# Three bias additions of a four-layer graph kernel, moved from GpSimd passes into TensorE's accumulation

### What does this kernel compute?

```python
# third layer, each of two rounds
hr = h @ wr.T + b_r
ctx = (attn * upper) @ hl + diag_a[..., None] * hs + (attn * lower) @ hr
# second and fourth layer, at their end
return out @ Wo.T + bo
...
x = _layernorm(x + _L1_gnn_ref(x, adj, adj, ...), axis=-1)
x = _layernorm(x + _L2_gnn_ref(x, adj, ...), axis=-1)
x = _layernorm(x + _L3_gnn_ref(x, adj, ...), axis=-1)
```

### Which lines change?

Four biases are loaded into two rows each (rows 32q and 32q+1 of one 128-row f16 tile), the high part of the 64-fold bias in the first and the rest in the second. A second f16 tile holds, for each bias, a 128x128 block with ones in these two rows and zeros elsewhere. `row_projection` opens the accumulation of each half with one matmul of these two, so that the bias is in PSUM with the product. The GpSimd passes `bias` and `xb`, their semaphores and the four 128-row broadcast loads of these vectors are gone.

```diff
+BIASES = ("L2_br0", "L2_br1", "L1_bo", "L3_bo")
...
 WALK = """                       (steps --L1:xb, ---L3:xb, --L2:hr0.bias, --L2:hr1.bias taken out)
...
+        bias_rows = sb("bias_rows", [P, D], F16)
+        bias_ones = sb("bias_ones", [P, len(BIASES), P], F16)
+        first_rows = sb("first_rows", [P, 2])
...
+                    if n == 3:
+                        sp.wait_ge(bias_cleared, len(BIASES))
+                        for q, name in enumerate(BIASES):
+                            sp.dma_start(bias_f32[32 * q:32 * q + 2, :],
+                                         vectors[name].unsqueeze(0).to_broadcast([2, D])).then_inc(bias_loaded, 16)
...
-            def row_projection(tile, weight, ht, full, turn):
+            def row_projection(tile, weight, ht, full, turn, bias=None):
...
                 if not turn.from_on(1):
                     pe.wait_ge(weight_split, w + 1)
+                    if bias is not None:
+                        pe.wait_ge(bias_ready, 1)
                 for g in range(2):
+                    if bias is not None:
+                        pe.matmul(tile[:, g * 512:g * 512 + D], bias_ones[:, BIASES.index(bias), :], bias_rows[:, :],
+                                  start=True, stop=False)
                     nodes = slice(g * P, (g + 1) * P)
                     split_products(tile[:, g * 512:g * 512 + D],
                                    [lambda k, h=h: h[:, k, nodes] for h in ht],
-                                   [lambda k, m=m: m[:, w, k, :] for m in (w_hi, w_lo)], full if g else None)
+                                   [lambda k, m=m: m[:, w, k, :] for m in (w_hi, w_lo)], full if g else None,
+                                   opens=bias is None)
...
-                    tile_free(kind, job, turn, "X" + l, "hl" + l)
+                    tile_free(kind, job, turn, "X" + l, "hl" + l, "hr" + l)
...
-                    pe.wait_ge(g_biased.sem, g_biased.at(kind, "hr" + l, turn))
...
-                    row_projection(tile, f"L2_{base[1]}{l}", g_ht, full, turn)
+                    row_projection(tile, f"L2_{base[1]}{l}", g_ht, full, turn,
+                                   f"L2_br{l}" if base == "hr" else None)
...
-                    row_projection(tile, f"{kind}_o", (t_hi, t_lo), full, turn)
+                    row_projection(tile, f"{kind}_o", (t_hi, t_lo), full, turn, f"{kind}_bo")
...
+                    if n + 4 == len(WEIGHTS):
+                        act.wait_ge(bias_loaded, 16 * len(BIASES))
+                        act.activation(bias_hi, bias_f32, ACT.Copy, scale=WSCALE).then_inc(bias_split, 1)
...
+            dve.memset(bias_f32, 0.0)
+            dve.memset(first_rows[:, 0:1], 0.0)
+            dve.memset(first_rows[:, 1:2], 1.0)
+            dve.memset(bias_ones[:, :, :], 0.0)
...
-                    dve.wait_ge(a_xb[kind].sem, a_xb[kind].at(kind, "x", turn))
...
-                elif part == "bias":
-                    pool.wait_ge(ps.reader(kind, job), ps.read_by["S"].at(kind, job, turn))
-                    pool.tensor_tensor(h_r[:, :, :], h_r[:, :, :], both_graphs(rows[f"L2_br{l}"]), ALU.add)\
-                        .then_inc(g_biased.sem, 1)
...
-                    pool.wait_ge(*filled(kind, "I", turn))
-                    pool.tensor_tensor(x_in[kind][:, :, :], x_in[kind][:, :, :], both_graphs(rows[f"{kind}_bo"]),
-                                       ALU.add).then_inc(a_xb[kind].sem, 1)
```

More of the change, by code:

```diff
@@ L96 @@
     --L1:X1.lo -L0:U0.add --L1:X0.lo ----L3:store --L1:S3.max ---L2:F.norm -L0:U0.exp --L1:S2 --L1:V.lo --L2:load
-    ---L3:I ---L3:load -L0:U0.adj -L0:H0.out --L1:S2.add ---L3:I.hi ---L3:I.lo --L1:P0 --L1:xb -L0:C0 --L1:S3.exp
+    ---L3:I ---L3:load -L0:U0.adj -L0:H0.out --L1:S2.add ---L3:I.hi ---L3:I.lo --L1:P0 -L0:C0 --L1:S3.exp
     --L1:S2.max -L0:C0.ctx --L1:S2.exp ---L3:Q ---L3:Q.hi --L1:P0.out --L1:X3 -L0:C0.stats -L0:C0.root --L1:X2
@@ L103 @@
     ---L3:S1.add --L1:Y.shift ---L3:S0 --L1:Y.norm -L0:H1 -L0:U1.mask --L2:I ---L3:S2 -L0:U1.add -L0:U1.exp
-    ---L3:S1.max -L0:H1.out -L0:U1.adj --L2:I.hi ---L3:S1.exp ---L3:xb ---L3:S0.add -L0:C1 ---L3:S0.max --L2:I.lo
+    ---L3:S1.max -L0:H1.out -L0:U1.adj --L2:I.hi ---L3:S1.exp ---L3:S0.add -L0:C1 ---L3:S0.max --L2:I.lo
     --L2:S0 -L0:C1.ctx -L0:C1.stats --L2:hr0 --L2:S0.max ---L3:X1 ---L3:V.lo ---L3:S0.exp --L2:S0.exp -L0:C1.center
     --L2:hl0 -L0:C1.root ---L3:X1.hi -L0:C1.apply -L0:F.res ---L3:X1.lo --L2:hr0.out ---L3:X0 --L2:hs0 -L0:F.stats
-    --L2:S0.delta --L2:hr0.bias ---L3:S2.add ---L3:S3 -L0:F.root --L2:hl0.out -L0:F.shift ---L3:X0.hi ---L3:X0.lo
+    --L2:S0.delta ---L3:S2.add ---L3:S3 -L0:F.root --L2:hl0.out -L0:F.shift ---L3:X0.hi ---L3:X0.lo
     --L2:X0 -L0:F.norm ---L3:P0 --L2:hs0.out -L1:I --L2:X0.mask ---L3:S2.max ---L3:S3.add -L1:I.hi -L1:I.lo
@@ L113 @@
     L0:I.hi -L1:K.stack_hi L0:I.lo -L1:Q.stack_lo --L2:hr1 -L1:K.stack_lo --L2:hl1 ---L3:T.hi ---L3:T.lo
-    --L2:hl1.out --L2:X1 --L2:hr1.out ---L3:Y --L2:hr1.bias ---L3:Y.res --L2:hs1 --L2:X1.mask ---L3:Y.stats
+    --L2:hl1.out --L2:X1 --L2:hr1.out ---L3:Y ---L3:Y.res --L2:hs1 --L2:X1.mask ---L3:Y.stats
     --L2:hs1.out ---L3:Y.root -L1:S1 -L1:S1.add -L1:S1.max ---L3:Y.shift --L2:C1 -L1:S0 L0:mL0 --L2:C1.ctx
@@ L239, in graph_stack_kernel @@
         rows = {n: sb(f"row_{n}", [P, D]) for n in (
-            "L0_b0", "L0_b1", "L0_a", "L0_c", "L1_bv", "L1_bo", "L2_bl0", "L2_bs0", "L2_br0",
-            "L2_bl1", "L2_bs1", "L2_br1", "L2_a", "L2_c", "L3_bv", "L3_bo")}
+            "L0_b0", "L0_b1", "L0_a", "L0_c", "L1_bv", "L2_bl0", "L2_bs0",
+            "L2_bl1", "L2_bs1", "L2_a", "L2_c", "L3_bv")}
+        bias_rows = sb("bias_rows", [P, D], F16)
+        bias_ones = sb("bias_ones", [P, len(BIASES), P], F16)
+        first_rows = sb("first_rows", [P, 2])
         cols = {n: sb(f"col_{n}", [P, C]) for n in ("L0_a", "L0_c", "L2_a", "L2_c")}
@@ L284, in graph_stack_kernel @@
         h_s = sb("h_s", [P, 2, D])
+        bias_f32 = h_r[:, 0, :]
+        bias_hi = h_s[:, 0, :].bitcast(F16)[:, 0:D]
         G["L0"]["t32"] = m_all[:, 0:2, :].rearrange("p s f -> p (s f)").bitcast(F32).rearrange("p (c t) -> p c t", c=C)
@@ L342, in graph_stack_kernel @@
         vector_link = sem("vector_link")
+        bias_cleared = sem("bias_cleared")
+        bias_loaded = sem("bias_loaded")
+        bias_split = sem("bias_split")
+        bias_ready = sem("bias_ready")
         ps = Tiles(sem("ps_full"), {"V": sem("ps_read_vector"), "S": sem("ps_read_scalar")}, psum)
@@ L373, in graph_stack_kernel @@
         g_negmax = signal("g_negmax", {"L2": {"0": "S0.max", "1": "S1.max"}})
-        g_biased = signal("g_biased", {"L2": parts("bias", "hr0", "hr1")})
         g_var = of_each(g_kinds, "var", {"C0": "C0.stats", "C1": "C1.stats", "F": "F.stats"})
@@ L390, in graph_stack_kernel @@
         a_exp = of_each(a_kinds, "exp", {b: f"S{b}.exp" for b in "0123"})
-        a_xb = of_each(a_kinds, "xb", {"x": "xb"})
         a_var = of_each(a_kinds, "var", {"x": "Y.stats"})
@@ L543, in _, with split_products @@
         def _(pe):
-            def split_products(tile, stationary, moving, last):
+            def split_products(tile, stationary, moving, last, opens=True):
                 (a_hi_, a_lo_), (b_hi_, b_lo_) = stationary, moving
@@ L548, in split_products @@
                     for n, (a, b) in enumerate(((a_hi_, b_hi_), (a_hi_, b_lo_), (a_lo_, b_hi_))):
-                        mm = pe.matmul(tile, a(k), b(k), start=(k == 0 and n == 0), stop=(k == C - 1 and n == 2))
+                        mm = pe.matmul(tile, a(k), b(k), start=(opens and k == 0 and n == 0),
+                                       stop=(k == C - 1 and n == 2))
                 if last is not None:
@@ L901, in _ @@
             dve.memset(G["L0"]["h_l"][:, :, :], 1.0).then_inc(ones_ready, 1)
+            dve.memset(bias_f32, 0.0)
+            dve.memset(first_rows[:, 0:1], 0.0)
+            dve.memset(first_rows[:, 1:2], 1.0)
+            dve.memset(bias_ones[:, :, :], 0.0)
+            dve.drain()
+            for q in range(len(BIASES)):
+                dve.memset(first_rows[32 * q:32 * q + 1, 0:1], 1.0)
+                dve.memset(first_rows[32 * q:32 * q + 1, 1:2], 0.0)
+                dve.memset(bias_ones[32 * q:32 * q + 2, q, :], 1.0).then_inc(bias_cleared, 1)
+            dve.drain()
             dve.memset(v_hi[:, :, :, :], 1.0).then_inc(ones_ready, 1)
@@ L931, in do @@
                        .then_inc(weight_split, 1)
+                    if n + 4 == len(WEIGHTS):
+                        dve.wait_ge(bias_split, 1)
+                        dve.scalar_tensor_tensor(bias_f32, bias_f32, WSCALE, bias_hi, ALU.mult, ALU.subtract)\
+                           .then_inc(bias_split, 1)
+                        dve.wait_ge(bias_split, 2)
+                        dve.tensor_scalar(bias_f32, bias_f32, first_rows[:, 1:2], None, ALU.mult).then_inc(bias_split, 1)
+                        dve.wait_ge(bias_split, 3)
```

(8 more changed lines are left out.)

### What does the profiler show before the change?

The page is one execution under the profiler, slowest core; times in us unless marked ns, Lnnn a source line. Parts: engine busy times, 40 slices in busy tenths (PEclk is TensorE's granted clock), DMA queues, the critical chain, the costliest instruction groups (busy, mean ns, idle before and its releaser), DMA issues.

```text
span 3184.3 us, 68143 instructions
## 1 busy us (share of the span) xinstructions
PE 2968.3 (93%) x27392; PEld 2264.6 (71%) x27392; DVE 2483.9 (78%) x5398; ACT 1642.2 (52%) x3413; POOL 674.3 (21%) x654
## 2 busy tenths in 40 slices
PE   4699999999999999999999999999999999999874
PEld 3467777777777777777777777777777777777653
DVE  5478788778878877887887887887788788778753
ACT  4345555555456555545655555555555565555432
POOL 1122122212212221212222121222122122212110
PEclk7799999999999999999999999999999999999976
DMA  7111111111111111111111111111111111111100
GB/s 198 27 36 41 41 45 37 48 44 38 44 41 42 39 44 49 36 46 41 40 41 44 46 36 49 37 37 47 44 40 42 41 43 37 44 49 37 37 16 27
DMA packets 244154, 141.05 MB, mean 44 GB/s; under 512 B 29312, under 2 KB 243840, under 8 KB 243840
## 3 DMA queue, kind: packets, MB, share of 16 engines
q1 hardware_dynamic: 243840, 136.70, 16.6%
HBM read 48.50 MB, written 12.58 MB: 19 GB/s over the span
## 4 chain that ended last, share of the span: by engine, by line
PE 75%; DVE 15%; ACT 5%; issue 3%; DVEq 1%; SPq 1%; POOL 0%; DMA 0%; POOLq 0%; ACTq 0%
PE ps L549 55%; PE ps L677 5%; PE ps L726 4%; PE ps L580 4%; PE ps L718 2%; DVE pt_lo L1150 2%; PE ps L666 1%; ACT h_s L827 1%; DVE L_h_l L1015 1%; DVE L_h_l L980 1%; DVE L_h_l L1000 1%; DVE L_h_l L1042 1%; DVEq L910 1%; DVE L_ht_lo L945 1%; DVE L_ht_lo L952 1%
## 5 line engine op out<-in xcount | busy, mean ns | idle before, releaser
L862 ACT ACTIVATE sc<-sc,L_neg_max 128x128 f32<-128x128 f32 x1536 | 471.9, 391 | 389.6 <-DVE L_neg_max L1129 385.3
L549 PE MATMUL ps<-w_hi,L_ht_hi 128*128 128x384 f16 x1536 | 503.6, 328 | 3.5 <-DVE pt_lo L1150 3.2
L549 PE MATMUL ps<-w_lo,L_ht_hi 128*128 128x384 f16 x1536 | 503.0, 327 | 0.0
L549 PE MATMUL ps<-w_hi,L_ht_lo 128*128 128x384 f16 x1536 | 502.8, 327 | 0.0
L1266 POOL TENSOR_TENSOR L_small<-L_small,neg_half 128x2 f32<-128x2 f32 x192 | 143.8, 749 | 1666.8 <-DVE L_small L1197 859.7
L549 PE MATMUL ps<-L_ht_hi,w_hi 128*128 128x256 f16 x1152 | 317.7, 276 | 13.8 <-issue 6.9
L549 PE MATMUL ps<-a_ht_hi,w_hi 128*128 128x256 f16 x1152 | 317.5, 276 | 4.7 <-DVE a_ht_lo L945 4.7
L549 PE MATMUL ps<-L_ht_lo,w_hi 128*128 128x256 f16 x1152 | 317.6, 276 | 0.0
L549 PE MATMUL ps<-L_ht_hi,w_lo 128*128 128x256 f16 x1152 | 317.5, 276 | 0.0
L549 PE MATMUL ps<-a_ht_lo,w_hi 128*128 128x256 f16 x1152 | 317.3, 275 | 0.0
L549 PE MATMUL ps<-a_ht_hi,w_lo 128*128 128x256 f16 x1152 | 317.2, 275 | 0.0
(11 more groups left out here) (146 smaller groups left out, 7689.4 us busy)
## 6 DMA issues: line engine op xcount, KB each, us to landing
stack_q<-qk_hi SPq DMA_DIRECT2D x512, 48.0 KB, 1.9
stack_k<-qk_hi SPq DMA_DIRECT2D x512, 48.0 KB, 1.9
adj<-adj SPq DMA_DIRECT2D x128, 128.0 KB, 2.6
x<-x SPq DMA_DIRECT2D x32, 384.0 KB, 3.1
stack_q<-qk_lo SPq DMA_DIRECT2D x256, 48.0 KB, 1.9
stack_k<-qk_lo SPq DMA_DIRECT2D x256, 48.0 KB, 2.0
out<-x SPq DMA_DIRECT2D x32, 384.0 KB, 2.8
adjt<-adj_t SPq DMA_DIRECT2D x32, 128.0 KB, 2.3
```

The source lines that it names most:

```text
L549: mm = pe.matmul(tile, a(k), b(k), start=(k == 0 and n == 0), stop=(k == C - 1 and n == 2))
L862: e = act.activation(sc[:, b % 2, h, :], sc[:, b % 2, h, :], ACT.Exp, bias=neg_max[kind][:, b, h:h + 1])
```

### What were the times without the change?

| what | value |
|---|---|
| median time | 3186.08 us |
| profiled execution | 3186.09 us, of which the program's span 3184.3 us |
| TensorE (PE) busy | 2968.3 us, 93% |
| VectorE (DVE) busy | 2483.9 us, 78% |
| ScalarE (ACT) busy | 1642.2 us, 52% |
| GpSimd (POOL) busy | 674.3 us, 21% |
| PE's share of the chain that ended last | 75% (DVE 15%, ACT 5%) |
| mean granted clock of TensorE | 0.973 |

### Did it help?

Change in run time: +0.84%.

The changed kernel takes 3213.26 us (median of 4 runs, 3211.33 to 3216.2) against 3186.01 us before (4 runs, 3184.26 to 3187.14). The ratio is 1.0084 with a 95% interval of 1.0071 to 1.0096: 27.25 us, or 0.8%, slower. The profiled execution took 3216.2 us, with a span of 3214.5 us.

A forecast was written before the change was run, and what follows sets the result against it. The prediction took TensorE's queue to bound the kernel: 3186 + 41.6 for added matmuls - 6 for partly hidden work and smaller loads = 3222 us, between 3206 and 3232 us 8 times in 10.

The forecast's parts named there:

- TensorE is the bound, and a matmul of 384 columns costs 0.162 us there: Middle of the run: TensorE busy 937.64 of 960 us, so each added matmul costs its full-queue step of 0.162 us.
- 41.6 us in all: TensorE's queue, four jobs per pair: 256 added matmuls at 0.162 us each, claimed to lengthen the run by 41.6 us.
- hr0's part: Ahead of the L692 transposes, which wait for VectorE: two matmuls, 0.32 us a pair, may fill that gap, at most 10 us.
- 6 us taken off for everything: Allowance for hr0's gap, the filling and draining at both ends, and smaller loads: 6 us together subtracted from the added time.
- The passes themselves lie on no path that sets the end: Middle of the run: none of TensorE's waits ends on GpSimd, so removing 128 GpSimd passes was given no gain of its own.
- The strongest way to the other side: Without GpSimd passes VectorE speeds up, nearly all TensorE waits vanish: near 3169 us; chance 0.05 for faster by over 0.2%.
- its 59 us of waits: TensorE's three waits on VectorE in the middle, about 0.5 to 1 us once a pair each, some 59 us in all.
- The ends hide a few more, and smaller loads help: TensorE's gaps while filling and draining hide some matmuls, and four small loads replace broadcast ones; within the 6 us taken off.

### Why was the prediction right, and where its sum was off?

The bias matmuls stand in four jobs of each pair: hr0 and hr1, the right projections of the two rounds of the third layer (L2), and Y, the output projection, in both attentions (L1 and L3). The main cause of the 27.25 us is TensorE's own queue: with the matmuls of hr1 and of both Y put into a kernel that had neither GpSimd passes nor bias matmuls, the time rose from 3180.35 to 3213.34 us. In the middle of the run no wait of TensorE became shorter by them (28.4, 16.5 and 14.2 us with them, 28.5, 16.5 and 14.2 us without), so each of these matmuls moves everything behind it by 0.1625 us.

- **TensorE is the bound, and a matmul of 384 columns costs 0.162 us there: right.** In the changed kernel the four jobs are 0.325 us longer each for their two matmuls. The projection from which the 0.162 us was read, and which was taken for a right one, was the self projection hs1; a right one has the same step. The Trainium skill ("TensorE: Matmul & The Clock Gate", section "Back-to-back issue gap") gives a lone matmul of N columns on the warm clock N/2.4 + 2.5 ns, an estimate of 162.5 ns for 384, and says that in a stream long ones come out shorter than that. The trace agrees with the first in a full queue, at a granted clock of 1.00, and shows none of the second.
- **41.6 us in all, of which hr0's part "may partly fill" a gap, within 6 us taken off for everything: the mechanism was right, the term mis-sized.** The gap is TensorE's wait for VectorE's tile `pt_lo`, 0.97 us a pair, and the part was nearly the whole. With hr0's 64 matmuls as the only bias matmuls the kernel took 3180.81 us, 0.5 us more than with none, instead of 10.4: the gap is three times their 0.325 us a pair, and what VectorE needs of the jobs between them and the gap still came early enough. VectorE came to `pt_lo` at its own pace: from the start of the step that splits L2's input to the start of `pt_lo` it took 12.57 us in one pair before (1560.30 to 1572.87) and 12.58 after (1576.73 to 1589.31). So TensorE came later to a date that did not move. Two thirds of the gap were still free: with three times as many matmuls in hr0 the time did not rise (3211.49 against 3213.26 us), and the wait was 0.2 us in all.
- **"The passes themselves lie on no path that sets the end": this step failed.** With the passes gone and nothing in their place the kernel took 3180.35 us, 5.4 us less than before. The prediction looked for waits of TensorE that end on GpSimd and found none; in the middle all but 0.3 us of them end on VectorE. But the passes acted through VectorE: where one began ahead of a VectorE instruction that reads two SBUF operands, that instruction stood still for the rest of the pass. In the profiled execution of the kernel before, this cost TensorE 1.76 and 1.73 us in the middle, and 1.5 us in the first pair; a fourth such case, near the end, cost it nothing. A wait for `pt_lo` before a projection, "3.2, 2, 1.6" (us in total, times, longest), was in the list of waits; beside rows that come once a pair it came twice, and it was the two of the middle. The rest of the difference between the two profiled executions is not shown to come from the passes: the kernel without them prepared for 1.0 us longer, and the kernel before lost 1.7 us near the end while TensorE's granted clock was 0.57 instead of 1.00.
- **The strongest way to the other side, the missing passes making VectorE faster and nearly all of its 59 us of waits vanish: wrong as a steady gain.** The waits stayed at 28.5, 16.5 and 14.2 us without the passes. It was right in kind for the few collisions.
- **The ends hide a few more, and smaller loads help: not borne out.** The 192 matmuls outside hr0 cost 33.0 us, 1.8 us more than 192 x 0.1625, and not less. In the profiled execution six of them, all at the ends, stood where the granted clock was 0.5 and held the queue for 0.3 us each instead of 0.16, some 0.9 us in all; the rest is within the spread of the runs. No gain by the loads shows: the second pair's input load was issued at 81.6 us before and between 80.3 and 84.1 us in the five kernels that have the small loads.

The sum as the runs have it: -5.4 for the passes, +0.5 for hr0, +33.0 for the rest, together 28.1 us where the direct comparison gave 27.25, within the spread of the runs. The forecast of 3222 us was 9 us high because it gave back 6 us of the 41.6 and the kernel gave back about 14, some 10 of them by hr0 and 5 by the passes.

### What carries over to other kernels?

Work moved to the busiest engine is paid for at its full price where that engine's queue is full, whatever it relieves elsewhere; ask for each place by itself whether a wait follows before anything else needs the result. A wait for an engine that keeps its own date can take in work placed ahead of it, up to its own length per turn, for nothing: here 0.97 us a pair was free and 0.325 was used. An engine that no wait names can still hold up the one that is named: look in the list of waits for those that come a few times and are long, not only for those that come every turn.

### What did the runs show of the hardware?

A GpSimd pass over SBUF and a VectorE instruction with two operands in SBUF exclude each other, nearly for their whole length. GpSimd's pass over 128x768 f32 takes 1.81 us alone and 2.36 us when it begins 0.28 us into VectorE's 0.96 us of `L_h_l<-L_h_l,x`. That instruction takes 2.55 us when GpSimd's pass began 0.07 us ahead of it, and one of 0.29 us (`L_exp_adj<-expu,adj`) took 1.83 us in the same way. The instruction that reads PSUM and one SBUF operand (`pt_lo<-ps,pt_hi`) ran beside the pass in its usual 0.95 us. The Trainium skill ("SBUF — State Buffer", section "SBUF: two separate sides") states this as an exclusive lock on a pair of ports, which a VectorE instruction with two SBUF inputs takes against a GpSimd one that reads SBUF, and which goes to the one that starts first for its whole length. These rows agree, in both directions. A shift of 0.35 us, from 0.28 us ahead of the pass to 0.07 us behind it, decided who waits, so such a loss comes in some pairs and not in others: in the profiled execution of the kernel before it was two of the 30 pairs in which these two instructions meet.
